# Key and value projections in runs of twelve matmuls, and rank counts in one fp32r pass

### Which function is being tuned?

```python
x = x + xattn(layernorm(x), ctx_1024, wq, wk, wv, wo, bo)   # 128 batches, 32 queries, 257 context rows, 16 heads of 16
x = x + attn(layernorm(x), mask, Wq, bq, Wk, bk, Wv, bv, Wo, bo)   # causal linear attention
x = x + ffn(layernorm(x), Wg, W1, W2, W3)                   # 8 experts, top 2

def xattn(x1, x2, wq, wk, wv, wo, bo):
    q = heads(x1 @ wq.T)
    k = heads(x2 @ wk.T)          # the projections that the change moves
    v = heads(x2 @ wv.T)
    attn = softmax(einsum('bhnd,bhmd->bhnm', q, k) * SCALE)
    return merge(einsum('bhnm,bhmd->bhnd', attn, v)) @ wo.T + bo

def ffn(x, Wg, W1, W2, W3):
    top_vals, top_idx = top_k(x @ Wg, 2)
    ...
```

### What was edited?

All four projection parts stay, but two are issued together: parts 0 and 1 in units with `g == 0`, parts 2 and 3 in units with `g == 2`; odd units have none. The other engines' orders are as they were. The rank counts' operands, the constant triangle and the 0 and 1 of `chosen_any`, become fp32r; the triangle is loaded into a free tile and copied once at the start.

```diff
-        chosen_any = att("chosen_any", [P, E])
+        chosen_any = att("chosen_any", [P, E], f32r)
...
-        tri_sb = att("tri_sb", [P, 2, P])
+        tri_r = att("tri_r", [P, 2, P], f32r)
...
-                             (causal_sb[:], causal), (tri_sb[:], tri), (expand_sb[:], expand),
+                             (causal_sb[:], causal), (num_t[:, 0:2], tri), (expand_sb[:], expand),
...
+            nc.vector.tensor_copy(tri_r[:], num_t[:, 0:2]).then_inc(setup, 1)
...
-                    if att:
-                        if b < 3:
-                            project(i, b + 1, g)
-                        elif nxt:
-                            project(i + 1, 0, g)
+                    if att and g % 2 == 0 and (b < 3 or nxt):
+                        for part in (g, g + 1):
+                            project(i + (b + 1) // BT, (b + 1) % BT, part)
...
-                            last = mm(f_ps[:, k * E:(k + 1) * E], tri_sb[:, k], chosen_any[:], start=True, stop=True)
+                            last = mm(f_ps[:, k * E:(k + 1) * E], tri_r[:, k], chosen_any[:], start=True, stop=True)
```

### What does the profiler show before the change?

The page is one execution under the profiler, slowest core; times in us unless marked ns, Lnnn a source line. Parts: engine busy times, 40 slices in busy tenths (PEclk is TensorE's granted clock), DMA queues, the critical chain, the costliest instruction groups (busy, mean ns, idle before and its releaser), DMA issues.

```text
span 1614.7 us, 49877 instructions
## 1 busy us (share of the span) xinstructions
PE 1516.0 (94%) x15962; PEld 1268.6 (79%) x15963; DVE 1026.0 (64%) x2621; ACT 863.6 (53%) x2489; POOL 827.0 (51%) x991
## 2 busy tenths in 40 slices
PE   6999999999999999999999999999972899999997
PEld 5788788788888888887888888887851788888886
DVE  3566666766767666667667666666665456556554
ACT  5666666666666666666666666665630232233222
POOL 4556555655556566556555565565532233333333
PEclk9999999999999999999999999999995999999999
DMA  4222222222212222212222122212147233333332
GB/s 147 70 64 63 68 65 62 78 66 67 67 62 68 78 62 62 71 62 72 72 62 72 62 68 72 68 62 72 59 141 233 58 52 52 59 52 53 56 55 39
DMA packets 89517, 115.89 MB, mean 72 GB/s; under 512 B 9616, under 2 KB 74640, under 8 KB 89360
## 3 DMA queue, kind: packets, MB, share of 16 engines
q1 hardware_dynamic: 70240, 84.78, 17.5%
q0 software_dynamic: 17520, 30.35, 9.1%
q10 hardware_dynamic: 1728, 0.37, 0.1%
HBM read 79.61 MB, written 35.86 MB: 72 GB/s over the span
## 4 chain that ended last, share of the span: by engine, by line
PE 61%; DVE 14%; DMA 10%; issue 9%; ACT 4%; POOL 1%; SPq 1%; POOLq 0%; ACTq 0%; DVEq 0%
PE bank L1099 16%; PE bank L1130 7%; PE score_ps L1118 7%; PE bank L1343 6%; DMA out<-ye,to_row 4%; DMA out<-padding,to_row 4%; DVE xn L720 4%; PE bank L1145 3%; PE bank L1281 3%; PE bank L1362 3%; PE bank L1175 2%; PE bank L1155 2%; PE bank L1185 2%; PE bank L1256 2%; PE bank L1247 2%
## 5 line engine op out<-in xcount | busy, mean ns | idle before, releaser
L400 ACT COPY prob_t<-bank 128x512 f32<-128x512 f32 x256 | 150.3, 587 | 215.1 <-PE bank L1130 211.6
L432 ACT ACTIVATE prob<-score_ps,neg_max 128x257 f32<-128x257 f32 x512 | 239.2, 475 | 26.0 <-DVE neg_max L725 21.8
L587 POOL TENSOR_TENSOR ctx_lo<-ctx_sb,ctx_hi 128x516 fp32r<-128x516 f32 x128 | 167.5, 1309 | 159.7 <-ACT ctx_hi L381 159.1
L725 DVE TENSOR_REDUCE neg_max<-score_ps 128x2 f32<-128x514 f32 x256 | 176.3, 689 | 84.8 <-PE score_ps L1118 84.8
L732 DVE TENSOR_TENSOR k_lo<-bank,k_hi 128x258 fp32r<-128x258 f32 x256 | 107.8, 421 | 125.1 <-ACT k_hi L389 125.1
L1130 PE MATMUL bank<-ident_sb,prob 128*128 128x128 f32 x1024 | 168.2, 287 | 0.0
L525 ACT CAST hid_hi<-score_ps 128x512 fp32r<-128x512 f32 x71 | 41.6, 586 | 206.7 <-PE score_ps L1350 206.7
L389 ACT CAST k_hi<-bank 128x258 fp32r<-128x258 f32 x256 | 97.2, 380 | 91.5 <-PE bank L1099 89.4
L1130 PEld LDWEIGHTS bank<-ident_sb,prob 128*128 128x128 f32 x1024 | 107.8, 141 | 35.3 <-ACT prob L432 0.2
L1025 DVE TENSOR_TENSOR hid_lo<-score_ps,hid_hi 128x512 fp32r<-128x512 f32 x71 | 49.1, 692 | 126.3 <-ACT hid_hi L525 126.3
L1099 PE MATMUL bank<-kv_hi,ctx_hi 128*128 128x256 f32 x512 | 126.4, 328 | 1.5 <-DVE k_lo L732 1.5
(11 more groups left out here) (170 smaller groups left out, 4237.5 us busy)
## 6 DMA issues: line engine op xcount, KB each, us to landing
ctx_sb<-ctx_t SPq DMA_DIRECT2D x128, 257.0 KB, 3.1
piece_sb<-w_expert SPq DMA_DIRECT2D x32, 384.0 KB, 3.3
w_rest<-piece_sb SPq DMA_DIRECT2D x32, 384.0 KB, 2.3
expert_lo<-w_rest POOLq DMA_DIRECT2D x8, 1536.0 KB, 11.0
xe<-routed SPq DMA_DIRECT2D x71, 129.0 KB
x_ln<-x SPq DMA_DIRECT2D x32, 128.0 KB, 2.4
x_res<-x SPq DMA_DIRECT2D x32, 128.0 KB, 2.7
out<-x SPq DMA_DIRECT2D x32, 128.0 KB, 1.7
```

What stands on the lines that cost most here:

```text
L400: nc.scalar.copy(prob_t[:, v % 2], pt_ps[:].rearrange("p (g m n) -> p g m n", g=2, m=2))\
L432: nc.scalar.activation(prob[:, g], score_ps[:, half, 0:M], ACT.Exp, bias=neg_max[:, 2 * v + half:2 * v + half + 1], scale=1.0, accum_out=r ...
L587: nc.gpsimd.tensor_tensor(ctx_lo[:, b % 2], ctx_sb[:], ctx_hi[:, b % 2].bitcast(f32), ALU.subtract).then_inc(ctx_lo_out, 1)
L725: nc.vector.tensor_reduce(neg_max[:, 2 * v:2 * v + 2], score_ps[:, :, 0:M], AX, ALU.max, negate=True)\
```

### What were the times without the change?

| | before |
|---|---|
| median of 3 runs | 1621.44 us (1620.6 to 1622.63) |
| the profiled execution | 1616.53 us, span 1614.7 us |
| busy over the span | PE 94%, DVE 64%, ACT 53%, POOL 51% |
| loop over tiles, 45 to 1170 us | PE 1094.45 of 1125 us, DVE 762.85, ACT 715.99, POOL 654.74, granted clock 1.00 |
| DVE maximum of the scores, L725 | x256, mean 689 ns |
| ACT exponential L432 and its sum | x512 each, mean 475 ns and 201 ns |
| TensorE rank counts L1297 | 4 matmuls a tile in the records, mean 235 ns |

### What did the forecast say?

The prediction took TensorE's matmul start-to-start distances in the tile loop as the bound. It summed 16 + 5 + 9 + 3 - 7 = 26 us, so 1621.4 - 26 = 1595 us, and predicted 1596 us, range 1578 to 1614 us.

### Did it help?

Change in run time: +0.5%.

The changed kernel takes 1629.5 us (median of 11 runs, 1626.31 to 1635.63) against 1621.36 us before (11 runs, 1619.33 to 1624.0): ratio 1.005, 95% interval 1.0039 to 1.0062. It is slower by 8 us. The profiled execution took 1631.3 us with a span of 1629.4 us.

What follows compares the result with a forecast made beforehand.

Steps and rivals of the forecast that it cites:

- The step that failed: Loop over tiles: TensorE, busy 1094 of 1125 us, sets the pace, so the distance between starts of its matmuls counts.
- The saving of a clean pair of units: Projections issued together: one entry and mostly one exit saved, 0.15 us per clean pair, 256 pairs, 38 us at most.
- That savings ahead of the wait for xn are lost: TensorE already waits 31.1 us for xn; time saved ahead only lengthens that wait, leaving about 16 + 5 us.
- That the waits for o_t nearly vanish: TensorE's 18.0 us of o_t waits nearly vanish behind 0.7 us more projections; half is lost to xn, leaving 9 us.
- The 7 us for new waits: Deduction in the sum for new waits of TensorE: 7 us off the removed waits and steps.
- The counts in one pass: Rank counts in one pass save perhaps 0.1 us a tile, 3 us, part lost to a wait for v_aug.
- The rival: Odd units' uncovered hand-overs: four a tile at 0.5 us, 62 us against some 45 saved, 1638 us; chance of slower 0.07.

### Why was the prediction wrong?

**The main cause of the outcome** is six matmuls. The change brought them from unit 9 into unit 8, ahead of the self attention's key, query and value projections, and there they stand on the chain that sets the tile's period. With these six alone back in unit 9 the kernel took 1603.9 us instead of 1629.5; with only the two projection parts of unit 8 issued together, beside the one-pass counts, it took 1642.4 us against 1619.8 us for the counts alone. So this one run of twelve matmuls costs 22.6 us, and the other seven save 15.9 us (1619.8 to 1603.9). The rest of the loss is time at half clock, four stretches worth 6.2 us by the profile: with the second half of unit 6's run put back into unit 7 the period stayed at 37.23 us, three of the four stretches were gone and the kernel took 1623.5 us. The parts add up roughly: from the counts alone, 22.6 less 15.9 and 4.6 for three stretches make 11.3 us, and 9.7 us were measured.

**The step that failed** is the first: that TensorE sets the pace of the loop because it is busy for 1094 of 1125 us, so that each start-to-start distance saved is time saved. Its busy time fell by 25 us and the kernel got slower. The Trainium skill (Trainium Kernel Development and Optimization, section Performance Expectations) says that matmul busy time is a bad metric for how close a kernel is to its roofline, since matmuls are pipelined. That is said of the roofline and not of a loop's pace, but this trace points the same way: the busy share fell from 94% to 92% while the time rose. The trace of the kernel before already had the sign: TensorE waited in every tile for xn (0.45 us) and for o_t (0.34 us in unit 7 and 0.20 us in unit 11). Here these waits tied TensorE to a chain through other engines, and the period is what that chain takes: xn, then TensorE to the self attention's projections, then VectorE (4.9 us to unit 11's value matmuls), then VectorE, ScalarE and GpSimd to heads_lo and the next tile. The prediction priced what leaves TensorE, and never asked what the moved matmuls now stand ahead of: 0.73 us a tile between xn and those projections.

**The saving of a clean pair of units** (one without other work in its odd unit), taken as 0.15 us, is 0.20 us where nothing else waits: units 0 and 1 fell from 3.59 to 3.38 us, units 12 and 13 from 5.37 to 5.18. Going from the small value matmuls straight to the scores takes 0.36 us, as long as going from them to a projection. The mechanism was right, and the size too small. But only three of the four clean pairs gained. From scores to the next pair's scores, us, median of the tiles between 200 and 900 us:

| units | 0, 1 | 2, 3 | 4, 5 | 6, 7 | 8, 9 | 10, 11 | 12, 13 | 14, 15 | period |
|---|---|---|---|---|---|---|---|---|---|
| before | 3.59 | 5.22 | 4.40 | 4.76 | 6.15 | 3.62 | 5.37 | 3.99 | 37.10 |
| changed | 3.38 | 5.38 | 4.41 | 4.75 | 6.21 | 3.45 | 5.18 | 4.47 | 37.23 |

Three clean pairs gained 0.57 us a tile together, some 18 us over 31 periods, where the sum had 16 us for all four. The fourth, units 14 and 15, grew by 0.48 us, as the scores behind it wait for heads_lo: that is where most of the 0.73 us between xn and the self attention's projections come out.

**That savings ahead of the wait for xn are lost** was right. From the matmuls that make x1 (unit 5) to those transposes it takes 5.35 us in both kernels, and the waits for xn inside the loop grew from 13.6 to 34.4 us. Part of these 5.35 us is worth a look: the xn that ends the wait took VectorE 1.62 us in the kernel before (from 616.77 us) and ended within 0.2 us of a GpSimd instruction over 128x768 that ran beside it (1.82 us from 616.42 us), while the xn of the same size before it took 0.41 us. No run separated the two, so that the one holds up the other isn't shown.

**That the waits for o_t nearly vanish** was right, from 18.0 to 0.5 us, but the 9 us that it put into the sum were never gained: the one in unit 7 stood ahead of the wait for xn, and that in unit 11 is part of VectorE's stretch, which took 4.92 us against 4.93 us before.

**The 7 us for new waits** were too little. The wait for v_aug alone came to 8.1 us, and the one for heads_lo, 15.5 us, wasn't in the sum at all: GpSimd's row of work at the tile's end had about 0.57 us of room before and has none now.

**The counts in one pass**, taken as 3 us less losses, gave nothing that can be measured alone (ratio 0.9997, 0.9988 to 1.0007): 0.23 us gained in units 8 and 9, 0.21 us lost to o_t in units 10 and 11.

**The rival**, four uncovered hand-overs in the odd units at 0.5 us each, had the side right and the cause wrong. The hand-overs do eat savings: units 2 and 3 grew by 0.16 us and units 4 and 5 stayed as they were, where about 0.20 us each should have been saved, and the wait for v_aug in unit 9 is 0.25 us. But they eat little more than that: with the other seven runs kept and only that of unit 8 split, the kernel beats the one before by 0.9%. No run covered units 3 and 5 again, so what that would bring is open.

**The clock** was not in the prediction. The profile of the changed kernel has four stretches of 3.4 us at a granted clock of 0.5, the lower of the two levels (1.2 GHz), and each makes its tile 1.54 us longer, 6.2 us in all.

### What carries over to other kernels?

Where the engine that looks busiest waits a little in every period, look for the chain that the wait belongs to, and lay the marks of one period side by side (here first scores, xn, value projection, unit 11, first scores). Filler work was free here where it stood in front of a wait (six matmuls moved into the wait for xn left the period at 37.23 us), and it cost its full length where it stood between the end of one wait and the work that others wait for (0.72 us a tile). Of eight equal runs of twelve matmuls seven together saved 16 us and one cost 23 us. When a loop's order is changed throughout, undo it one place at a time; a small total can be a large gain and a larger loss.

### What did the runs show of the hardware?

The granted clock of a TensorE that is busy for 94% of a loop still fell, for 3.4 us at a time, and each of the four falls in the changed kernel's loop came 1.0 to 1.3 us after transposes that had waited 1.05 or 1.38 us for xn, with small matmuls and another transpose group around the wait. The Trainium skill (TensorE: Matmul & The Clock Gate, section Part 1: The HAM clock gate) says that the gate sets the clock by how busy the array has lately been, and falls that come right behind a wait fit that. The wait isn't enough by itself: it is 1.05 us in nearly every tile, and three tiles with it fell. With unit 8's run split it was as long and only an early tile, with a wait of 1.39 us, fell; with that run moved behind the self attention's matmuls one tile with 1.05 us fell. Nor is it always needed: with unit 6's run split the early tile fell behind a wait of 0.50 us. Why these tiles and not the others is open; the runs show only that in the two changed orders with the wait back at 0.45 us no later tile fell.

Between kinds of matmuls TensorE lost a steady 0.1 us: within a run a pair of projection matmuls starts 0.24 us after the one before; the first pair takes 0.35 us to the next start when it stands behind the small value matmuls, 0.32 to 0.33 us when it stands behind the transposes (625.31 to 625.63 us in the changed kernel), and the last pair 0.33 us to the scores. That makes 0.2 us for each run of six that is merged into another.
